# Last additions of a mixture-of-experts kernel: four tiles a step, one scaling at the end

## The diff under test

The residual is kept in units of its share sum: when the hot experts' result is added, `x1` is multiplied by `e_sum` and the result added as it is, so that all later additions are plain sums and one multiplication by `p_toprec` ends each tile. The additions of the late results and of the first buffer, and of the last buffer for tiles 0 to 7, take four tiles in one VectorE instruction. Tiles 0 to 7 are scaled by ScalarE after their last addition; tiles 8 to 15 are scaled by ScalarE before it, and their last addition is still one instruction per tile that scales the loaded rows. Each late result has a place of its own in the eight banks of PSUM (two tiles to a bank) instead of a ring of four. The first scatter into each buffer writes instead of adding.

```diff
-LATE_BANKS = 4
+WIDE = 4
+WIDES = TILES // WIDE
+POST = 2
...
         def late_ps(t):
-            return ps[:, t % LATE_BANKS, 0:D]
+            return ps[:, t // 2, (t % 2) * D:(t % 2 + 1) * D]
+
+        def late_wide(g):
+            return ps[:, g * WIDE // 2:(g + 1) * WIDE // 2, :].rearrange("p b (c d) -> p (b c) d", d=D)
...
             for c in range(LAST):
-                sp.wait_ge(last_added, (c + 1) * w)
+                if c < POST * WIDE // w:
+                    sp.wait_ge(last_scaled, (c + 1) * w)
+                else:
+                    sp.wait_ge(last_added, (c + 1) * w - POST * WIDE)
                 sp.dma_start(out_view[:, c * w:(c + 1) * w, :], x1[:, c * w:(c + 1) * w, :]).then_inc(out_stored, 16)
...
-                pool.indirect_dma_start(sums[n], bass.IndirectOffsetOnAxis(ap=index[:, e:e + 1], axis=0),
-                                        ye[:, k % YRING, :], None, compute_op=ALU.add
-                                        ).then_inc(scattered[n], 16)
+                rows = bass.IndirectOffsetOnAxis(ap=index[:, e:e + 1], axis=0)
+                if k < SUMS:
+                    pool.indirect_dma_start(sums[n], rows, ye[:, k % YRING, :], None).then_inc(scattered[n], 16)
+                else:
+                    pool.indirect_dma_start(sums[n], rows, ye[:, k % YRING, :], None, compute_op=ALU.add
+                                            ).then_inc(scattered[n], 16)
...
-                        dve.scalar_tensor_tensor(x1[:, t, :], comb_ps(t % 2), p_toprec[:, t:t + 1], x1[:, t, :],
+                        dve.scalar_tensor_tensor(x1[:, t, :], x1[:, t, :], e_sum[:, t:t + 1], comb_ps(t % 2),
                                                  ALU.mult, ALU.add).then_inc(comb_added, 1)
...
-            def late_add(t):
-
-                dve.wait_ge(late_ready, t + 1)
-                if t >= 1:
-                    dve.wait_ge(last_half, t + 1)
-                dve.scalar_tensor_tensor(x1[:, t, :], late_ps(t), p_toprec[:, t:t + 1], x1[:, t, :],
-                                         ALU.mult, ALU.add).then_inc(late_added, 1)
...
-            for i in range(TILES // 2):
-                late_add(i)
-                first_add(2 * i)
-                first_add(2 * i + 1)
-            for i in range(TILES // 2):
-                late_add(TILES // 2 + i)
-                last_add(i)
-            for t in range(TILES // 2, TILES):
-                last_add(t)
+            def late_add(g):
+
+                t = g * WIDE
+                dve.wait_ge(late_ready, t + WIDE)
+                dve.tensor_tensor(x1[:, t:t + WIDE, :], late_wide(g), x1[:, t:t + WIDE, :], ALU.add
+                                  ).then_inc(late_added, 1)
+
+            def first_add(g):
+
+                t, n = g * WIDE, FIRST_DONE
+                for c in range(t // w, (t + WIDE) // w):
+                    dve.wait_ge(last_loaded[n][c], 2 * 16)
+                dve.wait_ge(late_added, g + 1)
+                dve.tensor_tensor(x1[:, t:t + WIDE, :], last[n][:, t:t + WIDE, :], x1[:, t:t + WIDE, :], ALU.add
+                                  ).then_inc(last_half, 1)
+
+            def last_add(g):
+
+                t, n = g * WIDE, LAST_DONE
+                for c in range(t // w, (t + WIDE) // w):
+                    dve.wait_ge(last_loaded[n][c], 2 * 16)
+                dve.wait_ge(last_half, g + 1)
+                if g < POST:
+                    dve.tensor_tensor(x1[:, t:t + WIDE, :], last[n][:, t:t + WIDE, :], x1[:, t:t + WIDE, :], ALU.add
+                                      ).then_inc(last_summed, 1)
+                else:
+                    for u in range(t, t + WIDE):
+                        dve.wait_ge(early_scaled, u - POST * WIDE + 1)
+                        dve.scalar_tensor_tensor(x1[:, u, :], last[n][:, u, :], p_toprec[:, u:u + 1], x1[:, u, :],
+                                                 ALU.mult, ALU.add).then_inc(last_added, 1)
+
+            late_add(0)
+            late_add(1)
+            first_add(0)
+            first_add(1)
+            late_add(2)
+            first_add(2)
+            last_add(0)
+            late_add(3)
+            first_add(3)
+            last_add(1)
+            last_add(2)
+            last_add(3)
...
+            def scale(g, ready):
+
+                for t in range(g * WIDE, (g + 1) * WIDE):
+                    act.activation(x1[:, t, :], x1[:, t, :], ACT.Copy, scale=p_toprec[:, t:t + 1]).then_inc(ready, 1)
+
+            def scale_early(g):
+
+                act.wait_ge(last_half, g + 1)
+                scale(g, early_scaled)
+
+            def scale_last(g):
+
+                act.wait_ge(last_summed, g + 1)
+                scale(g, last_scaled)
+
+            scale_early(2)
+            scale_last(0)
+            scale_early(3)
+            scale_last(1)
...
-                reused(pe, late_added, t, LATE_BANKS)
                 pe.wait_ge(late_hot_ready, t + 1)
```

More of the change, by code:

```diff
@@ L248, in build @@
         last_half = sem("last_half")
+        last_summed, early_scaled, last_scaled = map(sem, ("last_summed", "early_scaled", "last_scaled"))
         last_added = sem("last_added")
```

## The program it belongs to

```python
x = x + xattn(layernorm(x), ctx, ctx)          # 32 x 64 x 256, softmax over d
xf = layernorm(x).reshape(-1, 256)              # 2048 tokens
probs = softmax(xf @ router_weight)
topw, topi = top_k(probs, 8)
topw = topw / topw.sum(-1)                      # the share sum
# per batch row of experts, up to CAP = 128 tokens each:
h  = silu(xe @ gate_proj[e]) * (xe @ up_proj[e])
ye = h @ down_proj[e]                           # 128 x 256
out = zeros.at[tok].add(ye * weight)            # summed over a token's experts
x = x + out
```

## Where the time went without the edit

| what | value |
|---|---|
| median of 3 runs | 294.56 us |
| the profiled execution's own time | 293.95 us |
| span in its profile | 292.2 us |
| busy TensorE (PE) | 269.5 us, 92% of the span |
| busy GpSimd (POOL) | 195.8 us, 67% |
| busy VectorE (DVE) | 187.6 us, 64% |
| busy ScalarE (ACT) | 138.0 us, 47% |
| chain that ended last | PE 60%, DVE 20%, issue 7%, DMA 5%, POOL 4%, ACT 3% |

### Its profile

One profiled execution on the slowest core, in us unless ns is written; L12 is line 12 of the kernel. 1 busy time (PEld: TensorE's weight loads), 2 busy tenths in 40 slices (PEclk: granted clock), 3 DMA queues, 4 the chain that ended last, 5 costly groups with the idle time before them and its releaser, 6 DMA issues.

```text
span 292.2 us, 6335 instructions
## 1 busy us (share of the span) xinstructions
PE 269.5 (92%) x1955; PEld 209.6 (72%) x1955; DVE 187.6 (64%) x580; ACT 138.0 (47%) x419; POOL 195.8 (67%) x259
## 2 busy tenths in 40 slices
PE   8899999999999999899999999999999999984670
PEld 4555665656666889788888888888898898863440
DVE  3689999999973589925454544555553445232996
ACT  2679898898841778433332333323333333241000
POOL 7576766766535777778777877888787787873000
PEclk9999999999999999999999999999999999999796
DMA  7999978976442598888567876677767555556966
GB/s 233 377 362 337 284 258 250 365 243 185 152 127 70 128 293 265 223 173 169 113 145 164 175 164 124 139 174 167 171 111 157 98 103 84 91 70 107 353 235 220
DMA packets 31969, 55.95 MB, mean 191 GB/s; under 512 B 3777, under 2 KB 18625, under 8 KB 31937
## 3 DMA queue, kind: packets, MB, share of 16 engines
q1 hardware_dynamic: 21952, 38.77, 41.3%
q0 software_dynamic: 9984, 16.78, 30.9%
HBM read 39.91 MB, written 15.63 MB: 190 GB/s over the span
## 4 chain that ended last, share of the span: by engine, by line
PE 60%; DVE 20%; issue 7%; DMA 5%; POOL 4%; ACT 3%; DVEq 0%; ACTq 0%; POOLq 0%
PE ps L984 25%; PE ps L952 12%; PE ps L974 8%; DVE sbias L471 5%; PE ps L944 4%; POOL xe L424 3%; DVE slot_hot L568 3%; PE ps L961 2%; ACT probs L732 2%; PE ps L878 2%; DVE tok_sb L692 2%; DMA sum<-probs,index 2%; DVE tok_sb L683 2%; PE ps L863 2%; DMA xe<-table,index 2%
## 5 line engine op out<-in xcount | busy, mean ns | idle before, releaser
L435 POOL DMA_INDIRECT sum<-probs,index x48 | 75.7, 1576 | 18.5 <-issue 11.0
L984 PE MATMUL ps<-tok_sb,token_hot 128*128 128x256 bf16 x672 | 80.8, 272 | 0.0
L424 POOL DMA_INDIRECT xe<-table,index x64 | 63.7, 995 | 23.2 <-issue 17.4
L984 PEld LDWEIGHTS ps<-tok_sb,token_hot 128*128 128x128 bf16 x672 | 65.4, 97 | 13.4
L630 DVE COPY hT<-ps 96x128 f32<-96x128 f32 x64 | 18.4, 287 | 62.6 <-PE ps L961 62.3
L775 ACT ACTIVATE xeT<-ps 128x256 f32<-128x256 f32 x64 | 24.4, 383 | 71.6 <-PE ps L944 71.6
L952 PE MATMUL ps<-wgu_sb,xeT 128*128 128x192 f32 x256 | 52.3, 327 | 0.3 <-ACT xeT L775 0.3
L952 PEld LDWEIGHTS ps<-wgu_sb,xeT 128*128 128x128 f32 x256 | 40.1, 190 | 0.5 <-ACT xeT L775 0.5
L974 PE MATMUL ps<-wd_sb,hT 96*128 96x256 f32 x128 | 38.2, 381 | 0.1
L732 ACT ACTIVATE probs<-ps,sbias 128x256 f32<-128x256 f32 x64 | 29.4, 472 | 6.6 <-DVE sbias L471 6.5
L660 DVE TENSOR_TENSOR token_hot<-within,ps 128x1792 bf16<-128x1792 f16 x16 | 32.1, 2007 | 0.0
(11 more groups left out here) (114 smaller groups left out, 403.5 us busy)
## 6 DMA issues: line engine op xcount, KB each, us to landing
wgu_sb<-in_wgu SPq DMA_DIRECT2D x32, 384.0 KB, 4.0
tok_sb<-in_tok SPq DMA_DIRECT2D x16, 384.0 KB, 6.4
wd_sb<-in_wd SPq DMA_DIRECT2D x32, 192.0 KB, 4.4
sum<-zeros SPq DMA_DIRECT2D x2, 2176.0 KB, 11.0
wgu_sb<-sum SPq DMA_DIRECT2D x16, 256.0 KB, 6.1
table<-row SPq DMA_DIRECT2D x16, 160.0 KB, 2.6
out_x<-tok_sb SPq DMA_DIRECT2D x8, 256.0 KB, 2.2
xe<-table,index POOLq DMA_INDIRECT x64, 3.3
```

The source lines that it names most:

```text
L424: pool.indirect_dma_start(xe[:, r, :], None, table, bass.IndirectOffsetOnAxis(ap=index[:, e:e + 1], axis=0)).then_inc(gathered[r], 16)
L435: pool.indirect_dma_start(sums[n], bass.IndirectOffsetOnAxis(ap=index[:, e:e + 1], axis=0), ye[:, k % YRING, :], None, compute_op=ALU.add) ...
L984: mm = pe.matmul(comb_ps(t % 2), token_hot[:, t % 2, k // PARTS, :], ye_parts[:, k // PARTS, k % PARTS, :], start=(k == 0), stop=(k == HOT ...
```

## A guess before measuring

VectorE was taken to bound the tail, back to back from the first loaded pair; its last addition would come 4.4 us earlier, bunched stores leaving 3.3 us, plain scatters nothing. From 294.56 us it predicted 291.1 us, range 289.0 to 293.4.

## On the chip

Faster: a run takes 0.68% less time than it did.

The changed kernel took 291.03 us (median of 13 runs, 289.93 to 291.98) against 292.88 us for the kernel before (13 runs, 292.02 to 295.61): a ratio of 0.9932, with a 95% interval of 0.9909 to 0.9955. That is 0.68%, or 0.0068 x 292.88 = 2.0 us. The 294.56 us named before was the median of the first three of these runs, which happened to lie high.

What follows compares the result with a forecast made beforehand.

Steps and rivals of the forecast that it cites:

- The 294.56 us named before: Whole kernel: the median time of the kernel before, from which the prediction started to reach 291.1 us.
- The plain scatters may save GpSimd a microsecond early, off the path, and I count nothing.: First scatter into each of the two buffers: writing instead of adding saves GpSimd perhaps a microsecond, counted as no gain.
- 1.2 us a group instead of 1.6: VectorE's tail: one wide step per four tiles takes 1.2 us, replacing four narrow steps of 0.40 us each.
- the 1.5 us that would have undone the gain: Tail, not-faster case: wide steps over two banks run at 1.5 us and stores come as late as now; about 294.5 us.
- The last addition near 285.2 us, 4.4 us earlier.: End of VectorE's tail: from about 271.9 us, eight wide steps 9.8 us, eight narrow 3.2 us, waits some 0.3 us.
- a wait the sum had taken as nearly covered: Start of the tail: VectorE's first two late groups mostly fit ahead of the loads, as TensorE no longer waits for banks.
- the estimate went by 0.116: TensorE's late products: at the earlier profile's pace of 27 in 3.12 us, 96 end near 276 us.
- Stores then bunch: I count 3.3 us, not 4.4.: Kernel's end: six 256 KB stores from about 283 us at 330 GB/s need some 4.8 us, to about 288.9 us.
- the term of 3.3 us: Tail: net gain counted for wide steps and bank places after the bunched stores, against 4.4 us at the last addition.
- the term of nothing: The two plain scatters: no gain counted, since GpSimd's possible early microsecond was taken to lie off the path.
- The chance of 0.58: Whole kernel: chance given to faster by over 1%, beside 0.38 for within 1% and 0.04 for slower.

## Afterwards

### Why the prediction was right and wrong

The main cause of the 2.0 us is the two plain scatters, which the prediction had set aside. With them alone put into the kernel before, it took 291.33 us, 0.9944 of before (0.9922 to 0.9966). With them and a GpSimd delay that fell into a wait, it took 290.92 us, 0.9932, the ratio of the whole change. With everything else of the change and adding scatters, it took 292.21 us, 0.9984 (0.9946 to 1.0023), and with one of VectorE's steps moved besides, 292.0 us, 0.9962 (0.9935 to 0.9989): some tenths of a per cent may be the rest's.

**"The plain scatters may save GpSimd a microsecond early, off the path, and I count nothing."** This step failed. The microsecond was about right: a plain scatter keeps GpSimd 0.99 us, an adding one 1.58 us, so two save 1.2 us, of which 0.4 to 0.9 us reached the third scatter, because GpSimd then waited for ScalarE. But it wasn't off the path. GpSimd's share of busy time over the whole span, 67%, hid that in the expert loop it ran behind its work: one gather of 1.0 us and one scatter of 1.6 us per expert, 0.30 us between instructions, some 3.2 us a round nearly without other waits. What it lost at the start it still lacked at the end. From the first scatter to the last it took 143.5 to 145.1 us in the four profiles with adding scatters, and 141.3 to 143.1 us in the four with plain ones and no effective delay. The proof is the delay: with both plain scatters kept and 1.4 us of idle work put behind them, it took 145.3 us, the kernel took 293.8 us, 1.0026 of before, and its loads began at 267.21 us as before.

GpSimd's lateness reached the end in two ways. In the kernel before, its last scatter released the loads, and the loads released VectorE's additions (47 of the 48; one on a late result stood ahead of them). The prediction began its path only at the first loaded pair. In the changed kernel VectorE's steps on loaded rows waited for TensorE's late products instead, and there it is the gathers that show: in the profile with everything else of the change and adding scatters, the chain that ended last passes through a gather that TensorE waited for, and TensorE's last four products of the loop began 141.1 us after the first scatter. With the plain scatters no such wait is on the chain, and it was 139.4 us. The same gather, begun at 207.4 to 207.6 us, lies on the chain in a second profile of the kernel before (where TensorE waited 0.6 us for it, and 1.1 us that the profile puts down to nothing) and in the profile with both plain scatters and the 1.4 us of idle work. It lies on none of the four with plain scatters and no effective delay, but on two of the four with adding ones only.

The Trainium skill, page Perfetto Trace Analysis, section "Per-instruction lifecycle", says that the profiled window of a DMA that GpSimd issues is the writing of its descriptors and not the data's way. This case agrees: an adding scatter is 1.58 us on GpSimd and lands a median 3.9 us after its issue. The plain form shortens both, to 0.99 us and 2.4 to 2.7 us. With the delay the early landing stayed and the gain was gone, so it was the time on GpSimd that counted.

**The wide steps: "1.2 us a group instead of 1.6".** Right: 1.22 us long, 1.14 us apart, and the 1.5 us that would have undone the gain didn't come. The Trainium skill, page Perfetto Trace Analysis, section "Optimizing Scalar/DVE Operations", says that grouping into larger operations helps an engine that is saturated, since each instruction has an overhead; here one step for four saved 1.6 - 1.14 = 0.46 us.

**"The last addition near 285.2 us, 4.4 us earlier."** The place was right (284.62 us), the gain wasn't. It was reckoned from 289.62 us, the end in a kernel whose loads were late. The tail's own share is seen where the scatters are alike: adding scatters, 289.57 us with narrow steps and 287.56 us with wide ones; plain scatters, 286.59 us narrow (the run with the delay that fell into a wait) and 284.62 us wide. That is 2.0 us, not 4.4. It is a rough figure, from one profile of each kernel: the run with plain scatters alone, in its profile the slowest of its ten, ended its additions at 288.07 us, and the changed kernel without half of its stores at 285.30 us, so that plain pairs span 1.3 to 3.5 us. One reason is a wait the sum had taken as nearly covered: the wide order wants eight late tiles from TensorE before it touches a loaded row, and TensorE took 6.77 us for the 45 products on the chain up to there, 0.15 us each, where the estimate went by 0.116.

```profile
263.92 6.77 PE ps L1037 x45
```

Its granted clock was 0.64 of full speed in this stage, and 1.00 in the profile that the estimate was taken from. That profile was the exception: the same 27 products, 3.12 us there, took 4.77 to 5.94 us in the other eight, 5.94 us in the second profile of the kernel before. In all nine TensorE had just waited about 1.5 and 0.7 to 0.8 us for VectorE and ScalarE to split the last hot results, so these waits alone don't tell them apart. Windows of TensorE's late products, before and after (length, busy us of PE, PEld, DVE, ACT and POOL, then the granted clock as a share of full speed, DMA share and GB/s):

```profile
263.80:268.30 4.50, 3.60 (x30) 2.79 (x30) 1.34 (x3) 0.38 (x1) 1.75 (x2) 1.00 0.54 62
```

```profile
263.80:268.60 4.80, 4.68 (x28) 3.50 (x29) 0.93 (x2) 0.00 (x0) 0.00 (x0) 0.64 0.76 177
```

The mean of 0.64 lies between the two levels, 1.2 and 2.4 GHz. With adding scatters, an order in which VectorE touched loaded rows first only exchanged this wait for waits of 0.99 and 1.64 us for the loads.

**"Stores then bunch: I count 3.3 us, not 4.4."** Right in kind, and nearly in place (forecast drained by 288.9 us, measured 289.3 us). Mis-sized was what it leaves. The stores end 4.7 us after the last addition instead of 2.6 us: 2.1 us more, about what the wide steps gained. With the stores of tiles 0 to 7 left out, the changed kernel took 289.0 us (four runs) instead of 291.03 us and ended 2.6 us after its last addition. So the term of 3.3 us measured some 0.5 us, not clear of nothing (0.9984 of before with the scatters adding), and the term of nothing measured 1.6 to 2.0 us (0.9944 and 0.9932 with the plain scatters alone).

**The time and the chances.** The forecast of 291.1 us, range 289.0 to 293.4, held the measured 291.03 us, but by errors that cancel: it started from 294.56 us, 1.7 us above the median of 13 runs, and took 3.5 us off (its sum says 3.3), where 2.0 us was measured. That the number fits is luck. The chance of 0.58 stood on "faster by over 1%"; 0.68% falls into the next class.

**What stays open.** How much of the stores' 2.1 us is ScalarE's hold on the first four stores, and how much the rate of some 340 GB/s, wasn't separated. How much of the gain came by the loads and how much by TensorE wasn't separated either. And 1.2 us saved on GpSimd became 1.6 to 2.0 us in the time: the profiles show a candidate for the rest in waits inside the loop that differ from run to run (GpSimd's waits for an earlier scatter to the same buffer, from 120 to 250 us: 1.6 to 3.2 us in the four profiles with adding scatters, 0 to 1.9 us in the four with plain ones), but they weren't changed one by one.

### What to carry to other kernels

Look for an engine that is moderately busy but runs in lockstep, instruction after instruction with the same small gap, and follows its work with a lag: time saved early in it can come out at the end (here 1.2 us of its work, 1.6 to 2.0 us in the time), and its busy share over the whole kernel doesn't show it. When a chain of small steps is shortened at the very end, check the same moment for what leaves through the queue after it: here results that had been stored one by one as they were finished came in a bunch, and the wait for them took back about what the engine had gained. A delay put in to test a cause counts only where the trace shows that it moved the next instruction.

### What was not expected of the hardware

An indirect scatter that adds cost GpSimd 1.58 us to issue and a plain one 0.99 us, the same 128 rows of 1 KB; the plain ones landed 2.4 to 2.7 us after their issue, the adding ones 3.9 us (medians). With the tail changed and all scatters adding, TensorE's granted clock was 0.50 of full speed, the lower level, from 265.7 to 271.5 us, in the very stage where VectorE waited for it: 27 products took 5.91 us there, against 3.12 us in the first profile of the kernel before at 1.00. In the second profile of that same kernel they took 5.94 us, at 0.51. In all three it had just waited for VectorE at the end of the expert loop.
